# RMS scaling and two layer norms of a decoder moved from VectorE to ScalarE

### Which function is being tuned?

```python
def _layernorm(x, axis=-1, eps=1e-05):
    m = jnp.mean(x, axis=axis, keepdims=True)
    v = jnp.var(x, axis=axis, keepdims=True)
    return (x - m) / jnp.sqrt(v + eps)
...
def _rmsnorm(x, gamma):
    n = jnp.sqrt(jnp.sum(x * x, axis=-1, keepdims=True))
    return gamma * jnp.sqrt(jnp.float32(x.shape[-1])) * (x / n)
...
    x = x + rglru_out
    xn2 = _rmsnorm(x, gamma2)
    gz = xn2 @ W_grow.T
    mgate, mx = (gz[..., :GHID], gz[..., GHID:])
    mlp_out = jax.nn.gelu(mgate, approximate=False) * mx @ W_shrink.T
    return x + mlp_out
...
    x = x + _L1_attn_ref(_layernorm(x, axis=-1), ...)
    x = x + _L1_xattn_ref(_layernorm(x, axis=-1), ctx_1024, L1_xattn_W, L1_xattn_b)
    x = x + _L1_ffn_ref(_layernorm(x, axis=-1), ...)
```

### What was edited?

`scaled` and the calls of `normalise` for the second cross attention (XA2) and the expert (EXPERT) leave VectorE's list. ScalarE gets a function that writes the same tiles, with Copy and a scale per token for the RMS norm and Identity with scale and bias per token for the other two. The bias is minus mean times rstd; GpSimd computes it with two more small operations for each norm. The root of 128 goes into the grow weights. VectorE's and ScalarE's places are numbered anew; TensorE's and GpSimd's stay as they were.

```diff
@@ -125,6 +125,7 @@
         meanvar = sb("meanvar", [P, B, NT, 2])
         vareps = sb("vareps", [P, B, 2 * NT])
         rstd = sb("rstd", [P, B, 2 * NT])
+        shift = sb("shift", [P, B, NT])
 
 
         att = ExitStack()
@@ -208,7 +209,7 @@
             gain_done out_ready out_stored""".split()
         S = {n: es.enter_context(nc.semaphore(n)) for n in names}
 
-        of_batch = "eps_done ln_var ln_rstd ln_norm lnT_psum lnT_ready res_psum res_done".split()
+        of_batch = "eps_done scale_done ln_var ln_rstd ln_norm lnT_psum lnT_ready res_psum res_done".split()
         SB = {n: [es.enter_context(nc.semaphore(n + str(b))) for b in range(B)] for n in of_batch}
 
         block = es.enter_context(nc.Block())
@@ -316,9 +317,17 @@
                         .then_inc(SB["ln_rstd"][b], 1)
                 pool.tensor_scalar(vareps[:, b, 0:NT], meanvar[:, b, :, 1], 1.0, EPS, ALU.mult, ALU.add)\
                     .then_inc(SB["eps_done"][b], 1)
+                if k in (XA2, EXPERT):
+                    pool.tensor_scalar(shift[:, b, :], meanvar[:, b, :, 0], -1.0, 0.0, ALU.mult, ALU.add)\
+                        .then_inc(SB["scale_done"][b], 1)
                 pool.wait_ge(SB["eps_done"][b], k + 1 if k < RMS else k)
                 last = pool.tensor_tensor(rstd[:, b, 0:NT], vareps[:, b, 0:NT], halfpow[:, 0:NT], ALU.pow)
-                if k == REC:
+                if k in (XA2, EXPERT):
+                    last.then_inc(SB["scale_done"][b], 1)
+                    pool.wait_ge(SB["scale_done"][b], 2 if k == XA2 else 4)
+                    pool.tensor_tensor(shift[:, b, :], shift[:, b, :], rstd[:, b, 0:NT], ALU.mult)\
+                        .then_inc(SB["ln_rstd"][b], 1)
+                elif k == REC:
                     last.then_inc(S["rec_rstd"], 1)
                 else:
                     last.then_inc(SB["ln_rstd"][b], 1)
@@ -528,8 +537,20 @@
                 act.wait_ge(SB["lnT_psum"][b], k + 1)
                 act.activation(xT(b), bank(4 + b), ACT.Copy).then_inc(SB["lnT_ready"][b], 1)
 
+            def normalise(k, b):
+                act.wait_ge(SB["ln_rstd"][b], k + 1)
+                for i in range(NT):
+                    if k == RMS:
+                        last = act.activation(xn(b, i), y[:, b, i, :], ACT.Copy, scale=rstd[:, b, i:i + 1])
+                    else:
+                        last = act.activation(xn(b, i), xs[:, b, i, :], ACT.Identity, bias=shift[:, b, i:i + 1],
+                                              scale=rstd[:, b, i:i + 1])
+                    last.then_inc(SB["ln_norm"][b], 1)
+
             def scalar_step(n, b):
-                if n >= T_OF:
+                if n >= N_OF:
+                    normalise(NORM_STEPS.index(n - N_OF), b)
+                elif n >= T_OF:
 
                     norm_T(NORM_STEPS.index(n - T_OF), b)
                 elif n == XA_IN:
@@ -771,9 +792,9 @@
                     const(dve.tensor_scalar(fold_gb2[:, k, :], fold32[:], gb2_col[:, k:k + 1], None, ALU.mult))
                 const(dve.tensor_scalar(fold32[:], fold32[:], 1.0 / T, None, ALU.mult))
 
-            def scaled_weights(name, gamma):
-
-                const(dve.tensor_scalar(wr(name), wr(name), wr(gamma), None, ALU.mult))
+            def scaled_weights(name, gamma, factor):
+
+                const(dve.tensor_scalar(wr(name), wr(name), wr(gamma), factor, ALU.mult, ALU.mult))
 
             def later_weights(g, u):
 
@@ -790,9 +811,9 @@
                 elif (g, u) == (2, 1):
                     folded_gate_bias()
                 elif (g, u) == (2, 2):
-                    scaled_weights("winT", "gamma1")
+                    scaled_weights("winT", "gamma1", 1.0)
                 elif (g, u) == (2, 3):
-                    scaled_weights("growT", "gamma2")
+                    scaled_weights("growT", "gamma2", float(P) ** 0.5)
                     assert n_const == REC_CONST, n_const
                 elif (g, u) == (2, 4):
                     context_sums()
@@ -943,12 +964,6 @@
                     last = dve.scalar_tensor_tensor(xn(b, i), y[:, b, i, :], 1.0, y[:, b, i, :],
                                                     ALU.mult, ALU.mult, accum_out=sumsq[:, b, i:i + 1])
                 last.then_inc(SB["ln_var"][b], 1)
-
-            def scaled(b):
-                dve.wait_ge(SB["ln_rstd"][b], RMS + 1)
-                for i in range(NT):
-                    dve.tensor_scalar(xn(b, i), y[:, b, i, :], rstd[:, b, i:i + 1], float(P) ** 0.5, ALU.mult, ALU.mult)\
-                       .then_inc(SB["ln_norm"][b], 1)
 
             def vector_step(n, b):
                 if n == SUM:
@@ -987,8 +1002,6 @@
                     recurrence(b)
                 elif n == INNER_SUM:
                     inner_sum(b)
-                elif n == GROW:
-                    scaled(b)
                 elif n == SHRINK:
                     dve.wait_ge(S["mg_gelu"], HC * (b + 1))
                     dve.wait_ge(S["grow_psum"], 4 * b + 4)
@@ -997,14 +1010,10 @@
                     dve.wait_ge(S["hx_side"], b + 1)
                     residual(b, 4, side[:, b])
                     variance(b)
-                elif n == XA2_OUT:
-                    normalise(XA2, b)
                 elif n == EXPERT_VAR:
                     dve.wait_ge(S["p2_side"], b + 1)
                     residual(b, 5, side[:, b])
                     variance(b)
-                elif n == EXPERT_IN:
-                    normalise(EXPERT, b)
                 elif n == LAST_VAR:
 
                     dve.wait_ge(S["b2_side"], b + 1)
@@ -1419,6 +1428,7 @@
 (SUM, XA_VAR, XA_IN, XA_OUT, FFN_VAR, FFN_IN, GATE_MEAN, MIX, HIDDEN, FFN_OUT, REC_VAR, REC_IN, GATES, DECAY, SCAN, INNER_SUM,
  GROW, SHRINK, XA2_VAR, XA2_OUT, EXPERT_VAR, EXPERT_IN, EXPERT_HIDDEN, LAST_VAR, LAST_OUT) = range(25)
 T_OF = 100
+N_OF = 200
 NORM_STEPS = (XA_IN, FFN_IN, REC_IN, GROW, XA2_OUT, EXPERT_IN)
 
 POOL_STEPS = {SUM: (None, None, None, 0), FFN_VAR: (1, 2, 4, 5), XA_VAR: (None, None, None, 3),
@@ -1428,16 +1438,16 @@
 VECTOR_STEPS = {FFN_VAR: (0, 1, 5, 13), FFN_IN: (2, 3, 9, 16), SUM: (None, None, None, 4),
                 GATE_MEAN: (6, 12, 17, 21), XA_IN: (None, None, None, 7), MIX: (8, 14, 18, 24),
                 XA_OUT: (None, None, None, 10), HIDDEN: (11, 15, 20, 27), REC_VAR: (19, 22, 25, 29),
-                REC_IN: (23, 26, 31, 32), GATES: (28, 30, 33, 35), SCAN: (34, 36, 38, 42),
-                INNER_SUM: (37, 40, 41, 47), GROW: (39, 44, 45, 50), SHRINK: (43, 48, 51, 56),
-                XA2_VAR: (46, 52, 54, 59), XA2_OUT: (49, 55, 58, 60), EXPERT_VAR: (53, 61, 62, 65),
-                EXPERT_IN: (57, 63, 64, 66), LAST_VAR: (67, 68, 70, 73), LAST_OUT: (69, 71, 72, 74)}
+                REC_IN: (23, 26, 31, 32), GATES: (28, 30, 33, 35), SCAN: (34, 36, 38, 41),
+                INNER_SUM: (37, 39, 40, 44), SHRINK: (42, 45, 46, 50), XA2_VAR: (43, 47, 49, 51),
+                EXPERT_VAR: (48, 52, 53, 54), LAST_VAR: (55, 56, 58, 61), LAST_OUT: (57, 59, 60, 62)}
 SCALAR_STEPS = {T_OF + FFN_IN: (0, 1, 5, 10), FFN_IN: (2, 3, 7, 11), T_OF + XA_IN: (None, None, None, 4),
                 XA_IN: (None, None, None, 6), HIDDEN: (8, 9, 12, 14), T_OF + REC_IN: (13, 16, 21, 24),
                 REC_IN: (15, 17, 23, 27), GATES: (18, 20, 28, 31), DECAY: (19, 22, 29, 32),
-                SCAN: (25, 26, 30, 33), T_OF + GROW: (34, 36, 38, 41), GROW: (35, 37, 39, 42),
-                T_OF + XA2_OUT: (40, 43, 45, 47), T_OF + EXPERT_IN: (44, 48, 49, 52),
-                EXPERT_HIDDEN: (46, 50, 51, 53)}
+                SCAN: (25, 26, 30, 34), N_OF + GROW: (33, 36, 39, 43), T_OF + GROW: (35, 38, 41, 46),
+                GROW: (37, 40, 42, 47), N_OF + XA2_OUT: (44, 48, 52, 55), T_OF + XA2_OUT: (45, 49, 53, 56),
+                N_OF + EXPERT_IN: (50, 57, 59, 63), T_OF + EXPERT_IN: (51, 58, 60, 64),
+                EXPERT_HIDDEN: (54, 61, 62, 65)}
 TENSOR_STEPS = {T_OF + FFN_IN: (0, 1, 8, 16), FFN_IN: (2, 3, 10, 19), GATE_MEAN: (4, 5, 15, 21),
                 MIX: (6, 13, 18, 23), T_OF + XA_IN: (None, None, None, 7), XA_IN: (None, None, None, 9),
                 HIDDEN: (11, 17, 22, 26), XA_OUT: (None, None, None, 12), FFN_OUT: (14, 20, 24, 29),
```

### What did one profiled run look like?

How to read it: one execution, slowest core, us unless ns; L and a number is a source line. 1 busy time by engine, 2 the same in 40 slices (tenths; PEclk the granted TensorE clock), 3 DMA queues, 4 the chain that set the end, 5 groups by cost and what they waited for, 6 DMA issues and landing times.

```text
span 451.1 us, 7184 instructions
## 1 busy us (share of the span) xinstructions
PE 405.9 (90%) x2454; PEld 259.6 (58%) x2454; DVE 311.9 (69%) x827; ACT 223.9 (50%) x306; POOL 165.3 (37%) x273
## 2 busy tenths in 40 slices
PE   8879999999999999999796999999978785999993
PEld 7556576665666666656554454566423353677463
DVE  3678677687677777789668544435409989798575
ACT  3425666555565655655571323225678854324520
POOL 5014222322233212332624110420280689467851
PEclk8969999999999999999996999999998978999997
DMA  8992000000000000000000000000000000000002
GB/s 308 233 206 45 1 3 0 2 0 0 0 0 0 0 0 0 0 1 0 1 0 2 0 1 0 2 0 1 1 0 0 1 1 1 1 0 1 1 25 70
DMA packets 7232, 10.27 MB, mean 23 GB/s; under 512 B 475, under 2 KB 4827, under 8 KB 7080
## 3 DMA queue, kind: packets, MB, share of 16 engines
q1 hardware_dynamic: 7208, 9.96, 8.6%
HBM read 8.91 MB, written 1.05 MB: 22 GB/s over the span
## 4 chain that ended last, share of the span: by engine, by line
PE 60%; DVE 16%; ACT 11%; POOL 6%; issue 5%; POOLq 0%; DVEq 0%; ACTq 0%
PE ps L1290 15%; PE ps L1298 9%; PE ps L1097 6%; PE ps L1140 6%; PE ps L1115 5%; PE ps L1309 3%; ACT probs L488 3%; DVE negmax L647 2%; PE ps L1161 2%; ACT kstack L454 2%; DVE negmax L650 1%; DVE km L638 1%; PE ps L1149 1%; POOL rstd L320 1%; PE ps L1083 1%
## 5 line engine op out<-in xcount | busy, mean ns | idle before, releaser
L488 ACT ACTIVATE probs<-ps 128x1024 f32<-128x1024 f32 x80 | 80.3, 1023 | 43.6 <-PE ps L1115 43.1
L300 POOL TENSOR_SCALAR_AFFINE_SELECT probs<-probs 128x256 f32<-128x256 f32 (+1 forms) x80 | 38.5, 488 | 90.0 <-ACT probs L488 90.0
L1097 PE MATMUL ps<-km,qstack 128*128 128x512 f32 (+3 forms) x256 | 67.3, 362 | 1.8 <-DVE km L638 1.8
L1115 PE MATMUL ps<-mstack,km 128*128 128x512 f32 (+3 forms) x256 | 57.8, 346 | 3.8 <-DVE negmax L651 2.9
L1097 PEld LDWEIGHTS ps<-km,qstack 128*128 128x128 f32 x256 | 45.3, 197 | 14.6 <-issue 8.9
L647 DVE TENSOR_REDUCE negmax<-ps 128x2 fp32r<-128x1024 f32 x32 | 39.1, 1224 | 20.1 <-PE ps L1102 20.1
L1290 PE MATMUL ps<-tiles,rw 128*128 128x512 f32 x96 | 46.0, 620 | 6.2 <-ACT tiles L529 6.2
L1140 PE MATMUL ps<-probs,vx 128*32 128x256 f32 (+3 forms) x512 | 44.4, 442 | 0.3
L1115 PEld LDWEIGHTS ps<-mstack,km 128*128 128x128 f32 x256 | 38.0, 193 | 8.0 <-DVE negmax L651 5.5
L650 DVE TENSOR_REDUCE negmax<-ps 128x2 fp32r<-128x768 f32 x32 | 30.6, 957 | 9.0 <-PE ps L1108 8.0
L529 ACT ACTIVATE tiles<-ps 128x512 f32<-128x512 f32 x21 | 12.4, 595 | 49.1 <-PE ps L1149 49.1
(11 more groups left out here) (184 smaller groups left out, 744.3 us busy)
## 6 DMA issues: line engine op xcount, KB each, us to landing
tw_sb<-in_tw SPq DMA_DIRECT2D x8, 512.0 KB, 18.5
rw<-in_restw SPq DMA_DIRECT2D x1, 2658.0 KB, 11.1
xs<-in_x SPq DMA_DIRECT2D x4, 256.0 KB, 4.2
out<-tiles SPq DMA_DIRECT2D x4, 256.0 KB, 2.3
aw<-in_attnw SPq DMA_DIRECT2D x1, 418.5 KB, 3.5
rows<-in_rowsw SPq DMA_DIRECT2D x1, 192.0 KB, 13.1
ctxT_sb<-in_ctxT SPq DMA_DIRECT2D x1, 154.0 KB
ctxn_sb<-in_ctxn SPq DMA_DIRECT2D x1, 154.0 KB
```

The lines of the kernel that those rows point to most:

```text
L300: pool.affine_select(out=v[:, :, 0:P], in_=v[:, :, 0:P], pattern=[[0, n], [1, P]], compare_op=ALU.is_ge, fill=0.0, base=0, channel_multipl ...
L488: act.activation(probs[:, g % 2, u * UNIT:(u + 1) * UNIT].rearrange("p (a n) -> p a n", a=2), bank(2 * (LAST_SLOTS[u] if last and g == NG ...
L1097: pe.matmul(s[:, c:c + w], qstack[:, g % 2, i * P:(i + 1) * P], km[:, (g % 2) * HG + j, 0:w], start=(c % 512 == 0), stop=False)
L1115: last = pe.matmul(s[:, c:c + w], km[:, (g % 2) * HG + j, i * P:(i + 1) * P], mstack[:, g % 2, T - w:T], start=True, stop=True)
```

### What were the times without the change?

| | us |
|---|---|
| median of 3 runs | 454.39 (453.84 to 454.5) |
| profiled execution | 452.8 |
| its span | 451.1 |
| TensorE busy (matmul) | 405.9 (90%) |
| VectorE busy | 311.9 (69%) |
| ScalarE busy | 223.9 (50%) |
| GpSimd busy | 165.3 (37%) |
| chain that ended last | PE 60%, DVE 16%, ACT 11%, POOL 6%, issue 5% |

### What was expected?

The prediction took TensorE to bound the stretch from 396.5 to 420 us, gated by two supports. Its terms, +1.4 + 1.8 - 2.4 = +0.8 us, gave 455.2 us, slightly slower, range 452.6 to 457.8.

### Did it help?

The edit cost 2.0% of the run time.

| | kernel before | changed kernel |
|---|---|---|
| median | 454.12 us (453.8 to 454.5, 4 runs) | 463.6 us (461.73 to 464.53, 4 runs) |
| profiled execution, its span | 452.8, 451.1 us | 464.53, 462.8 us |
| ratio | | 1.0203, 95% interval 1.0169 to 1.0237 |

The changed kernel is 2.0% slower, some 9 us.

A forecast was written before the change was run, and what follows sets the result against it.

The forecast's parts named there:

- TensorE's work is unchanged and only its holes can be won, 2 to 3 us between 402 and 420 us: From 402 to 420 us, freeing VectorE can gain only TensorE's real holes, estimated at 2 to 3 us.
- ScalarE's operations are no dearer, 0.25 to 0.3 us each: Moved norm operations take 0.25 to 0.3 us for 128 columns on ScalarE, some 1.1 us a batch, no dearer than before.
- Batch 0's scaling waits for the decay step, +1.4 us: Batch 0's RMS scaling waits for ScalarE's decay step until 371.78 us; batch 2's output product slips, +1.4 us carried to 402.
- GpSimd's two added operations cost +1.8 us: Two more GpSimd operations per norm, about 0.45 us; four norms before the first expert norms on the path, +1.8 us.
- VectorE no longer waits for rstd and ScalarE normalises at once, -2.4 us: VectorE's 6.2 us of rstd waits ahead of the next residual go, and ScalarE normalises at once: -2.4 us.

### Why was the prediction wrong?

The forecast was 455.2 us, 0.8 us slower, with a range to 457.8. Measured were 463.6 us in one series and 464.0 in another, 1.9 to 2.0% slower. The direction was right and the size was not, and the direction was largely luck: of the two costs that outweighed the gain in the sum, +1.4 us for a delay on ScalarE was real but too small, and +1.8 us for GpSimd's chain was not what the changed kernel paid. Without the latter the sum would have been -1.0 us, a faster kernel.

**The main cause is the place of the norms in ScalarE's in-order list.** Three things in this fixed list held TensorE up. The first RMS scaling stood behind a decay step (2.7 us of lag in the trace with what followed). The first layer norm stood behind an RMS scaling whose rstd came late (2.05 us). And each norm was put right ahead of the copy of its own transposed tiles, so ScalarE goes norm (1.64 us), wait for TensorE's four transposes, copy (0.60 us), next norm, and TensorE waits in turn (the remaining 3.1 us, together with one norm that stood behind the expert's activations). With all operations left on the same engines and only ScalarE's list rearranged, norms ahead of the previous copy and batch 0's RMS scaling ahead of a decay step, the kernel took 451.89 us, against 464.0 for the changed kernel in the same series and 453.94 for the kernel before. The rearrangement without the move ahead of the decay step gave 458.94 us against 454.54 for the kernel before in its series.

Point by point:

- *TensorE's work is unchanged and only its holes can be won, 2 to 3 us between 402 and 420 us.* The limit is right, the holes were put too large: TensorE was idle for 1.08 of the 23.50 us from 396.5 to 420 us before, and with the rearranged list none was won; the trace gains 0.43 us after 300 us, by a product that ran at full clock this time (2.05 us in place of 3.66). The time cannot be told from before (ratio 0.9985, 0.9943 to 1.0028). Freeing 14 us of VectorE bought nothing measurable.
- *ScalarE's operations are no dearer, 0.25 to 0.3 us each.* Mis-sized. They took 0.481 us with scale and shift and 0.389 us with the scale, four in 1.63 and 1.27 us. I had taken the estimate from activations without a scale or bias per token. "No dearer than before" was nearer: VectorE's means were 402 and 388 ns, though four took only 1.08 and 0.86 us at their shortest. This is not the main cause: with these durations and a better list the loss was gone.
- *Batch 0's scaling waits for the decay step, +1.4 us.* The mechanism is right, the size too small. With the RMS scaling alone moved, the kernel lost 2.4 us in the trace and 0.5% in time, with 1.9 us of TensorE's waiting ahead of the transposes. VectorE took up the delayed product 1.65 us later in the changed kernel, and the scan behind it took 3.29 us for 2.47, there and with the RMS scaling alone; the sum had no term for that.
- *GpSimd's two added operations cost +1.8 us.* Right for the wrong arrangement. Added alone to the kernel before, where VectorE's list stands behind each rstd, they cost 2.2 us in the tail (and the time was 1.0% longer, 0.5 to 1.5%, part of it from an earlier stretch). In the tail of the changed kernel ScalarE waited for no shift; with its list rearranged it did, and the whole tail lost 0.75 us with them still in.
- *VectorE no longer waits for rstd and ScalarE normalises at once, -2.4 us.* This is the step that failed. I looked at ScalarE's share of busy time (7.52 of 23.50 us) and not at what stands ahead of and behind each norm in its list. In place of a gain the tail, from 387 us to the end, lost 5.1 us in the trace. 2.05 us came where the norm of batch 0, ready at 397.5 us, stood behind the RMS scaling of batch 3, whose rstd came at 400.13; 1.40 us where three norms and copies took turns from 410.5 to 418.8 us; 1.31 us where the norm of batch 3, ready at 421.05 us, stood behind four activations of the expert until 423.26; and 0.36 us after that. With the two layer norms alone on ScalarE the trace lost 3.5 us there and the kernel took 458.96 us. With the norms ahead of the copies, and that of batch 0 ahead of the RMS scaling, the tail lost 0.75 us.
- *The granted clock* had no term in the forecast. In a second trace of the changed kernel it was 0.76 from 417 to 424 us, where the first had 1.00, and 1.7 us more were lost around there. TensorE had waited in both ahead of it, so the waits alone don't tell when the clock falls.
- Of the 11.7 us between the two profiled runs, 3.9 were there at 300 us, before any moved operation. In the second trace of the changed kernel it was 4.3. The early lag is also in the trace of the rearranged kernel that took 451.89 us (4.2 us), so it isn't what separates the two. That trace is of an execution of 456.6 us; five others of the same kernel took 451.24 to 451.30 us, so its executions differ by about as much as this lag. Whether an altered program makes such a start likelier was not settled.

### What carries over to other kernels?

An engine with idle time in every stretch is still a bad home for a step if its list is fixed: write down, for each moved operation, what stands ahead of it and when that is ready, and what behind it now waits. If an engine has to both produce tiles for a transpose and copy the transposed tiles out, put the next batch's producer ahead of this batch's copy; here this and one norm put ahead of a step that was not ready gave 4.4 us in the trace, 2.7 and 1.7 us. And a long chain on a neighbour (GpSimd here) matters by who stands behind it: the same two operations cost 2.2 us in one arrangement and were hidden in another.

### What did the runs show of the hardware?

**Start.** The kernel before ran between 451.45 and 457.44 us in two later series of 35 runs, after four runs within 0.7 us. The start shows one reason. The same two products in the timeline of the kernel before and of the changed kernel:

```profile
6.42 0.41 PE L1047 MATMUL ps<-av_sb,aw 128*32 128x128 f32 x2
...
13.13 1.02 PE L1065 MATMUL ps<-a_xT,wq_T 128*128 128x512 f32 x2
```

```profile
7.06 0.64 PE L1056 MATMUL ps<-av_sb,aw 128*32 128x128 f32 x2
...
15.37 1.76 PE L1074 MATMUL ps<-a_xT,wq_T 128*128 128x512 f32 x2
```

The later one still has matmuls at the length of the lower of the two clock levels (1.2 and 2.4 GHz), and is 3.3 us behind by 40 us; the traces of eight profiled executions fall into two groups there, -1.4 to 0 and 3.1 to 3.4 us. The first record of full clock stands at 4.1 to 5.6 us in the first group and at 16.4 to 17.0 us in the second. The Trainium skill ("TensorE: Matmul & The Clock Gate", What's actually happening) says that the moment of the change to full clock depends on where the first matmul falls in a count that does not start with the kernel, and so varies from run to run, by about half a microsecond. The traces agree that it varies; by how much, the measurement decides, and here the moments lie up to 13 us apart. They don't show the count.

**VectorE beside GpSimd.** Four tiles that VectorE scaled in 0.86 us took 3.74 us when a GpSimd product of 2.40 us began meanwhile. The scan of batch 3 took 3.29 us in the changed kernel's first trace, where a GpSimd sum of 2.03 us had begun 0.95 us before it, and 3.36 us in the second, where such a sum (1.46 us) began 0.82 us into it; it took 2.47 us in the kernel before, where that sum (1.37 us) began 0.3 us before the scan's end. The Trainium skill ("SBUF — State Buffer", Who interferes with whom) says that the two share a pair of ports, held by one for a whole instruction while the other is blocked. These rows are of that kind; no run here took GpSimd's product away to show it.
